# Quantised cross-attention on one core: spreading single-job groups among double-job groups, and splitting the two jobs of four groups

## What was changed

`JOBS_AT` was ten groups with two jobs, four with one, and a last one with two. It becomes runs of three groups with two jobs and then one with one (the first run has two groups): 2 2 1 2 2 2 1 2 2 2 1 2 2 2 1, again 26 jobs. In the groups 1, 4, 8 and 12 the second job no longer follows the first but stands behind the fourth score tile, before the sums. `EPI_SLOT`, the group of the first body behind which a block's outputs are turned, goes from 13 to 6; both are groups with one job. Nothing is added to or taken from the work.

```diff
-JOBS_AT = [2] * 10 + [1] * 4 + [2]
+SINGLE = (2, 6, 10, 14)
+JOBS_AT = [1 if s in SINGLE else 2 for s in range(GROUPS)]
+SPLIT = (1, 4, 8, 12)
...
-EPI_SLOT = 13
+EPI_SLOT = 6
...
                     score_tile(s, 0)
                     score_tile(s, 1)
-                    next_jobs(JOBS_AT[s])
+                    next_jobs(1 if s in SPLIT else JOBS_AT[s])
                     score_tile(s, 2)
                     score_tile(s, 3)
+                    if s in SPLIT:
+                        next_jobs(1)
```

## The computation

```python
attn = jnp.einsum('bhqd,bhkd->bhqk', q, k)
attn = jax.nn.softmax(attn.astype(jnp.float32), axis=-1)
attn = _fq_unsigned(attn, axis=-1)          # round(attn / (rowmax / 255)) * (rowmax / 255)
out = jnp.einsum('bhqk,bhkd->bhqd', attn, v)
```

## The kernel as it stood

| what | value |
|---|---|
| median of three runs | 8869.47 us (8868.29 to 8872.59) |
| profiled execution, its own time | 8867.96 us |
| its span, first to last instruction | 8866.1 us |
| granted TensorE clock, mean over the span | 0.958 |

### Its profile

How to read it: one execution, slowest core, us unless ns; L and a number is a source line. 1 busy time by engine, 2 the same in 40 slices (tenths; PEclk the granted TensorE clock), 3 DMA queues, 4 the chain that set the end, 5 groups by cost and what they waited for, 6 DMA issues and landing times.

```text
span 8866.1 us, 223739 instructions
## 1 busy us (share of the span) xinstructions
PE 8189.6 (92%) x60312; PEld 2600.3 (29%) x60312; DVE 6542.9 (74%) x6161; ACT 5480.9 (62%) x12138; POOL 5204.2 (59%) x3573
## 2 busy tenths in 40 slices
PE   8954999999999999999999999999999999988688
PEld 4510222222222222222222222222222222222343
DVE  8989777777777777777777777777777777720466
ACT  2300776767676767676767676767767676767333
POOL 5733665656565656565656565656656565666356
PEclk9955999999999999999999999999999999999789
DMA  5663011110102020202020202010111101020000
GB/s 162 209 163 93 12 26 20 21 24 18 27 13 33 11 34 12 34 12 34 12 34 12 34 11 34 12 28 17 25 20 24 21 18 28 17 42 7 10 4 4
DMA packets 305414, 303.94 MB, mean 34 GB/s; under 512 B 50718, under 2 KB 297802, under 8 KB 300458
## 3 DMA queue, kind: packets, MB, share of 16 engines
q1 hardware_dynamic: 304682, 303.13, 15.7%
q10 hardware_dynamic: 672, 0.16, 0.0%
HBM read 226.31 MB, written 76.71 MB: 34 GB/s over the span
## 4 chain that ended last, share of the span: by engine, by line
PE 63%; DVE 17%; issue 13%; POOL 2%; DVEq 1%; ACT 1%; DMA 1%; SPq 0%; ACTq 0%; POOLq 0%
PE psum L1395 21%; PE psum L1364 18%; DVE mpart L1185 14%; PE psum L1322 13%; PE psum L1374 4%; PE psum L1287 2%; POOL mix L391 1%; ACT y L1084 1%; PE psum L653 1%; DVEq L1185 1%; PE psum L1356 1%; DVE act_c L532 1%; PE psum L1420 1%; POOL kq L933 1%; POOL kq L926 1%
## 5 line engine op out<-in xcount | busy, mean ns | idle before, releaser
L1185 DVE TENSOR_REDUCE mpart<-psum 128x978 f32 x4992 | 5654.8, 1172 | 1510.3 <-PE psum L1322 1399.1
L1084 ACT ACTIVATE y<-psum 128x400 f32<-128x400 f32 x11520 | 5082.2, 504 | 2078.9 <-PE psum L1395 2011.6
L1004 POOL TENSOR_SCALAR xh<-y 128x1600 f16<-128x1600 f32 x2880 | 4397.9, 1527 | 2830.7 <-PE psum L1374 2025.1
L1395 PE MATMUL psum<-QT,K 99*128 x11520 | 3104.3, 340 | 61.0 <-ACT y L1084 54.7
L1364 PE MATMUL psum<-y,ones 128*17 128x400 f32 x23048 | 2539.2, 507 | 0.0
L1322 PE MATMUL psum<-K,QS 48*128 48x489 bf16 x9984 | 1782.8, 390 | 322.6 <-DVE mpart L1185 207.6
L1395 PEld LDWEIGHTS psum<-QT,K 99*128 x11520 | 879.3, 97 | 2495.0 <-issue 2294.7
L1374 PE MATMUL psum<-xh,vwin 128*16 128x400 f16 x11528 | 1019.6, 335 | 0.7 <-POOL xh L1004 0.7
L1322 PEld LDWEIGHTS psum<-K,QS 48*128 48x128 bf16 x9984 | 464.7, 93 | 1680.1 <-issue 873.5
L1364 PEld LDWEIGHTS psum<-y,ones 128*17 128x17 f32 x23048 | 402.4, 95 | 618.2 <-issue 617.8
L1374 PEld LDWEIGHTS psum<-xh,vwin 128*16 128x16 f16 x11528 | 322.6, 90 | 628.6 <-POOL xh L1004 364.5
(11 more groups left out here) (180 smaller groups left out, 2138.6 us busy)
## 6 DMA issues: line engine op xcount, KB each, us to landing
K<-kT_parts SPq DMA_DIRECT2D x204, 240.0 KB, 8.3
vwin<-v_int SPq DMA_DIRECT2D x579, 80.0 KB, 1.9
K<-kT_parts SPq DMA_DIRECT2D x772, 45.8 KB
kT_parts<-part SPq DMA_DIRECT2D x135, 256.0 KB, 3.2
K<-kT_parts SPq DMA_DIRECT2D x102, 242.0 KB, 8.4
src<-in_ctx_dram SPq DMA_DIRECT2D x46, 512.0 KB, 4.6
v_float<-kv SPq DMA_DIRECT2D x45, 512.0 KB, 5.2
vin<-v_float SPq DMA_DIRECT2D x9, 2560.0 KB, 10.1
```

What stands on the lines that cost most here:

```text
L1004: pool.tensor_scalar(xh[:, g % YR, :, :], y[:, g % YR, :, :], INT_STEP, 0.0, ALU.mult, ALU.add)\
L1084: act.activation(y[:, s % YR, j, :], s2_bank(GT * s + j), ACT.Exp).then_inc(exp_done, 1)
L1185: dve.tensor_reduce(mpart[:, t, ds(2 * cp + j, 1)], s1_buf(n)[:, :, 0:CHALF], AX.XY, ALU.max)\
L1395: pe.matmul(s2_bank(t), K3[0:MROW, h % 2, ds(c * REGION + t * P, P)], queries, start=True, stop=True).then_inc(s2_ready, 1)
```

## Forecast, written ahead of the run

Neither PE nor DVE is full; they take turns at waiting. Per head 4 x 0.30 + 8 x 0.34 + 1.08 = 5.00, over 15 heads 75 us, gave 8794 us; range 8770 to 8835, own range 8779 to 8818.

## Timing with the edit

The edit saved 0.97% of the run time.

The median goes from 8868.88 us to 8783.11 us (8780.52 to 8785.16, four runs), a ratio of 0.9903 with a 95% interval of 0.9886 to 0.9920. The forecast was 8794. The profiled execution took 8781.10 us, 86.9 less than that of before (8867.96).

What follows compares the result with a forecast made beforehand.

Steps and rivals of the forecast that it cites:

- The rule of the waits: In runs of two-job groups, every second group waits 0.27 us for a PSUM tile; a one-job group restarts the count.
- Both rivals that hung on the split: Split group dear: 8938 us, chance 0.07; waits only move to third groups: milder form 8848 us, chance 0.06.
- The rule against the split: In split groups, changing the array's tiling mode drains TensorE: 0.10 us for a change, forecast to lie inside 2.63.
- the fourth tile's wait: In single and split groups, the fourth score tile waits for the group's first EXP, its weights loading at +1.07.
- First bodies: Four per head: with group 2 single, its sums start 0.28 us sooner; gain taken as 0.30 each.
- The rival that said more would be gained there: Group 2 of the first bodies gives its full 0.75 us: 27 us more, 8767 us, chance 0.05.
- The end of a head: Last group now single, so the last reduction and DVE's and PE's chain behind it come 1.08 us sooner per head.
- Third bodies: Among the eight later bodies of a head, each forecast to gain 0.34 us, between 0.24 and 0.39.

Runs made afterwards that it cites:

- split_only: Kernel before, its order of jobs kept, with the second job of groups 0, 4, 6 and 8 behind the second score pair: 8883.08 us, ratio 1.0016.
- order_only: Changed kernel with no group split, the new order of jobs alone: 8809.72 us, ratio 0.9935.
- split_all: Changed kernel with all eleven double groups split, not only four: 9040.33 us, ratio 1.0200.
- mx_psum: Changed kernel with DVE's partial maxima of the head's end kept in PSUM instead of SBUF: 8773.46 us, ratio 0.9892.

## Review

### Why the prediction was right, and where two of its terms were not

**The rule of the waits held.** A run of double groups pays in every second one, and a single group starts the count again. The order with runs of two, three, three and three has four waits in a body, the order before five, and the one with runs of four, two, two and three also five: 36.70, 36.97 and 37.01 us. The split was forecast as nearly neutral to a wait in later bodies (2.63 against 2.66), and is: split_only leaves the body's length at 36.97, order_only costs 0.12 in a body. Both rivals that hung on the split are answered: it is not dear where it hides a wait, with 0.31 from job to sums as taken; and the third group waits 0.04, not 0.27.

**The rule against the split** (the Trainium skill, TensorEngine Tiling (Array Packing), Key Properties: a change of the tiling mode drains TensorE) agrees with the trace so far: a lone job leads to other work in 0.31, score tiles or sums, and to another job in 0.21. No run shows the drain by itself. As forecast, nothing comes on top of 2.63. But the prediction put the drain inside the fourth tile's wait, and the lengths say that the two add up. Over the second bodies of heads 1 to 14 the fourth score tile follows the third by 0.18 in the first group of a run and by 0.32 in split and single groups; these 0.14 and the 0.10 of the change make 0.24 of the 0.25 that split_all measures. The sum of 2.63 held both, since its step of 0.31 from job to sums has the change in it.

**First bodies: the term was 0.30, bounds 0.1 and 0.45, the trace has 0.58 in three of four.** The rival that said more would be gained there came partly true. The forecast counted the second job that leaves group 2. order_only measures that part: group 2 takes 3.88 instead of 4.21, 0.33 against 0.28 forecast. The rest is the split of group 1, which the step "first bodies" left out. Its second score pair no longer stands behind a waiting job, so ACT is through with group 1's EXPs sooner and takes the old sums out sooner. ACT's timeline, before and then after, in the first body of block 1:

```profile
3315.94 0.51 ACT L1078 ACTIVATE acc_s<-psum 128x400 f32<-128x400 f32 x1
```

```profile
3288.37 0.50 ACT L1080 ACTIVATE acc_s<-psum 128x400 f32<-128x400 f32 x1
```

Group 2 began at 3315.50 before; after, it begins at 3288.20:

```profile
3288.20 0.51 PE L1397 MATMUL psum<-QT,K 99*128 x2
...
3289.68 0.51 PE L1424 MATMUL psum<-yx,ones_x 128*17 128x400 f32 x1
3289.69 0.53 PE L1366 MATMUL psum<-y,ones 128*17 128x400 f32 x3
...
3291.80 0.51 PE L1397 MATMUL psum<-QT,K 99*128 x2
```

So the eviction comes 0.17 into the group instead of 0.44, the sums 1.48 instead of 2.08, and the group takes 3.60. In order_only and split_only, where group 1 is not split, the eviction still comes at 0.44. In the first body of block 0 only 0.22 was gained: group 2 is 0.76 shorter, but groups 0 and 1 are 0.43 longer, at a mean granted clock of 0.929 in that body instead of 0.938.

**The end of a head: the term was 1.08, no less than 0.8, and the trace has 0.19 at the transpose.** This step failed by its mechanism and not only by its size. It said that DVE's chain "waits for nothing else". It does: its first product reads two operands from SBUF, and the chain, now 1.08 earlier, meets POOL's last rounding. Before, it met only the last 0.15 of it, and took what it always takes. All engines' timeline at the end of head 4 before:

```profile
3187.88 1.53 POOL L1004 TENSOR_SCALAR xh<-y 128x1600 f16<-128x1600 f32 x1 [0.96 <-PE psum L1374]
...
3189.26 0.17 DVE L1194 TENSOR_TENSOR mx<-mx,qstep 128x13 f32<-128x13 f32 x1
```

mx_psum shows it: with one operand in PSUM the product takes 0.18 during that rounding. The Trainium skill, SBUF — State Buffer, Who interferes with whom, states the rule: a VectorE instruction with two SBUF inputs contends with a GpSimd instruction that reads SBUF; what they share is locked, and the one that comes second blocks fully. The trace agrees: 1.07 instead of 0.17, ending with the rounding. I had asked what the earlier reduction would release, but not what it would then collide with.

**Third bodies** gained 0.50 instead of 0.34: the step to the next block took 0.41 over a single group's 2.32, where it had taken 0.51 over a double one's 2.38. I had not counted it.

Per head the first bodies gave 0.76 more than forecast and the end 0.87 less. That these two nearly cancel is luck, and it makes the sum (75 forecast, 86 measured) better than its terms. The second and third bodies gave 0.68 more. Of the 86.9 of the profiled executions 81 lie in heads 0 to 14, where the order of jobs is, and 6.1 behind them. The windows of head 15's first body and of all that follows, before and then after:

```profile
7822.99:7860.75 37.76, 34.67 (x252) 9.91 (x251) 0.41 (x2) 26.09 (x62) 21.91 (x15) 0.87 0.32 48
7860.75:8866.10 1005.35, 827.48 (x4518) 334.53 (x4514) 386.88 (x363) 475.82 (x982) 573.12 (x425) 0.91 0.04 10
```

```profile
7742.29:7778.44 36.15, 32.30 (x252) 9.66 (x252) 0.41 (x2) 26.07 (x62) 21.88 (x15) 0.95 0.34 50
7778.44:8779.30 1000.86, 821.96 (x4518) 332.64 (x4514) 386.84 (x363) 475.38 (x982) 572.71 (x425) 0.91 0.04 10
```

The columns are the length, the five engines' busy times, the granted clock, the DMA share and GB/s. 1.6 of the 6.1 goes with a granted clock of 0.95 instead of 0.87. Of the other 4.5, 3.3 lie behind head 15's last score tile, where nothing was changed: 617.6 at a mean granted clock of 0.862 instead of 620.9 at 0.855. Over the ten kernels of this case that stretch took from 617.6 at 0.862 to 624.2 at 0.849, longer at the lower clock. The forecast had nothing there, and why the clock came out as it did was not tried.

### What to carry to other kernels

When two engines hand each other two buffers, the total of a wait in the profile is no measure of what removing it brings: 295 us of waits went and 78 us were gained, because what covers a wait has a price of its own. Work out a recurrence from three distances of the trace (write to read, read to read, read to the next write) and count the waits that an order makes; that count, not how evenly the light groups are spread, told 8810 from 8862 us here. And where a chain moves earlier, look for what other engines do at its new time, and whether both read their operands from SBUF.

### What was not expected of the hardware

A VectorE product of 128 x 13 numbers with both operands in SBUF took 1.07 us beside a GpSimd instruction, and 0.18 with one of them in PSUM. And the first body of a head, which begins after PE has done almost nothing for 6 to 7 us, goes with the granted clock: in one execution of mx_psum two such bodies of the same work took 43.95 us at a mean granted clock of 0.85 and 39.90 at 0.95 (columns as above).

```profile
2250.63:2294.58 43.95, 43.65 (x304) 11.70 (x303) 30.07 (x28) 27.12 (x62) 21.87 (x15) 0.85 0.33 49
3622.41:3662.31 39.90, 39.49 (x304) 11.53 (x304) 29.89 (x28) 26.90 (x62) 21.87 (x15) 0.95 0.35 54
```

The split_only run has the same in every fourth head. So a difference of some 10 us between two kernels can come from these bodies alone. Over heads 1 to 14 these bodies took 41.16 in mx_psum and 40.81 in the changed kernel, 4.9 us more in all, while head 0's took 3.0 less. Of mx_psum's 13 us at the ends of the heads 6.8 reach the time of its profiled execution; 1.9 of the rest lie in these 15 bodies and 3.5 behind head 15's last score tile, at a granted clock of 0.855 instead of 0.862. When the clock comes back was not varied by itself.
